# A 16-batch attention and FFN kernel: transposing x on TensorE instead of by DMA

## The chip, the cores and the metric

One Trainium2 chip, one of its cores. The metric is the device time of one execution in microseconds (us); lower is better. The engines are TensorE (PE in the profile, PEld for its weight loads), VectorE (DVE), ScalarE (ACT), GpSimd (POOL) and SyncE (SP), which here issues every DMA.

## The reference

The input x has 16 batches of 1024 tokens with 256 channels. Each batch goes through a block of Nystrom attention (16 heads of 16 channels, 64 landmarks, each the mean of 16 tokens) and a routed FFN. Cut to what matters here:

```python
x = x + layernorm(attn(layernorm(x), w_qkv, w_proj))
x = x + layernorm(ffn(layernorm(x), ...))

# attn, with xn = layernorm(x)
Q, K, V = split(xn @ w_qkv)                 # 1024 tokens x 256 each
Q_l, K_l = means of Q, K over 16 tokens     # 64 landmarks
k1 = softmax(Q @ K_l.T); k2 = softmax(Q_l @ K_l.T); k3 = softmax(Q_l @ K.T)
SV = (k1 @ iterative_inv(k2)) @ (k3 @ V)    # six iterations
out = SV @ w_proj

# ffn: losses of 8 experts choose one expert per batch
base = xn2 @ W_base + b_base
a = relu(xn2 @ Wa_down[idx] + ba_down[idx]); adapter = a @ Wa_up[idx] + ba_up[idx]
```

The projections need the normed x with its channels on the partitions, that is transposed: x arrives with tokens on the partitions.

## The kernel before

The kernel runs the 16 batches one after the other in `body(b, more)`, written once for each engine; each engine works through its own list, and semaphores tie the lists together. The FFN of batch b-1 is woven into the attention of batch b. `more` is true for all batches but the last. There is no scheduler: the order on each engine is the order of the code.

**x of the next batch.** While batch b is in its middle, x of batch b+1 (`xin`, 128 partitions x 8 token tiles x 256) is normed by GpSimd. ScalarE writes the fp16 high half over it (`halves1`, signal `xhi`), GpSimd the fp16 low half (L485, signal `xlo`); both lie in `xin16`. Then SyncE issues two DMA transposes (L374; L343 for batch 0), which write `xT`: both halves of all eight token tiles, 32 blocks of 128x128. The signal is `xt_in`. TensorE also multiplies `xin16` with a small pooling matrix (`pool_tokens`, L799, 32 matmuls of 8 columns) into a PSUM bank named `pl`; ScalarE (`pooled`, L573) and VectorE (`pooled`, L1362) make the high and low half of the landmark tokens `xlT` of it.

**The PSUM ring.** Attention uses three banks, `ringA`, in turn. `USES_A` lists the uses of a batch in their order, such as `("pk", k)` for a projection or `("pr", k)` for the output projection; use n takes bank n mod 3, and `get` makes TensorE wait until the reader of the use three places earlier is done (`freed[...]`). `AHEAD` names the kinds that already belong to the next batch. The list is filled up with `pad` to a multiple of three.

**The boundary between two batches.** On TensorE: the output projection of batch b, tiles 0 and 1 (`pr`, L1041), the last attended values (`attend(b, 3)`, L1011), `pool_tokens(b + 1)`, tiles 2 and 3 of the output projection; then `project(b + 1)` with its first projections `pk` (`three`, L778: six matmuls to a bank). ScalarE copies each `pr` bank to `ao`, which lies in `QS` (`attn_out`, L648). VectorE finishes `attended` (L1518), for which tiles 2 and 3 of the output projection wait, then `pooled`, then the statistics of `ao`.

**After it.** ScalarE and VectorE write the halves of each `pk` bank to `stage` (L582, L1370). SyncE copies them to `KS` and `QS` with 48 small DMAs a batch (L394), then issues the fold rows (L398, `QlB<-F3T`), for which the first scores of kernel 3 wait (`scores3`, L941). SyncE's other work at the boundary: storing batch b-1 (L363), x for the residual (L358) and, when `pl` is full, x of batch b+2 into `xin` (L383).

**A model for the new part.** The FFN side already transposes on TensorE: `transpose2` (L1052) writes four 128x128 blocks, matmuls against an identity, into one bank of `ringF`, and ScalarE copies each bank to `x2T` (`transposed2`, L661).

Of the kernel before, what the change touches and what calls it, by code (L numbers as in the profile page):

```python
# [17 lines left out]
F16 = mybir.dt.float16  # L18
# [17 lines left out]
def first(batch):  # L36

    return isinstance(batch, int) and batch == 0


def sandwich_kernel(nc, x, w_qkv, w_proj, W_base, b_base, Wd1, bd1, Wd2, bd2, Wa_down, ba_down, Wa_up, ba_up, out):
    B, N, C = x.shape
# [21 lines left out]
    with ctx:  # L64
        def sb(name, shape, dt=F32):
            return ctx.enter_context(nc.sbuf_tensor(name, shape, dt))

        def sig(name, per_batch, unit=1):
            return Signal(ctx.enter_context(nc.semaphore(name)), per_batch, unit)
# [43 lines left out]
        vtmp = sb("vtmp", [P, 4, T])  # L113
        xT = sb("xT", [P, T, 2, KC, P], F16)
        xlT = sb("xlT", [P, 2, KC, M], F16)
# [64 lines left out]
        USES_A += [("s1", k) for k in range(8)] + [("ss", 1)] + [("s1", k) for k in range(8, 16)]  # L180
        USES_A += [("pr", 0), ("pr", 1), ("pl", 0), ("pr", 2), ("pr", 3)]
        AHEAD = ("pl",)
        USES_F = ([("x2h", k) for k in range(4)] + [("x2l", k) for k in range(4)] + [("xs", 0), ("h", 0)]
# [50 lines left out]
        xlo = sig("xlo", 2)  # L234
        xt_in = sig("x_transposed", 2, 16)
        xl_hi = sig("xl_hi", 1)
# [86 lines left out]
        def _(sp):  # L323
# [15 lines left out]
            load(f_bb, b_base.rearrange("(a c) -> a c", a=1))  # L339
            def first_transposes():  # L340
                for g in range(2):
                    sp.wait_ge(xlo.sem, xlo.at(0, g + 1))
                    sp.dma_start_transpose(xT[:, 4 * g:4 * g + 4, :, :, :].rearrange("p t a k n -> p (t a k) n"),  # L343
                                           xin16[:, 4 * g:4 * g + 4, :].rearrange("p t c -> p (t c)")).then_inc(xt_in.sem, 16)

            first_transposes()
            sp.wait_ge(s_setp.sem, POOL_CONSTS)
# [16 lines left out]

            def transposes(b):
                if not first(b):
                    sp.wait_ge(full["pk"].sem, full["pk"].at(b - 1, 8))
                    sp.sem_inc(s_apart, 1)
                    sp.wait_ge(full["pv"].sem, full["pv"].at(b - 1, 4))
                    sp.sem_inc(s_apart, 1)  # L370
                for g in range(2):
                    sp.wait_ge(xlo.sem, xlo.at(b, g + 1))
                    sp.sem_inc(s_apart, 1)
                    sp.dma_start_transpose(xT[:, 4 * g:4 * g + 4, :, :, :].rearrange("p t a k n -> p (t a k) n"),  # L374
                                           xin16[:, 4 * g:4 * g + 4, :].rearrange("p t c -> p (t c)")).then_inc(xt_in.sem, 16)

            def body(b, more):
                if more:
                    sp.wait_ge(full["pl"].sem, full["pl"].at(b, 1))
                    sp.sem_inc(s_apart, 1)  # L380
                    sp.wait_ge(xt_in.sem, xt_in.at(b, 2))
                    sp.sem_inc(s_apart, 1)
                    sp.dma_start(xin[:, :, :], tok(x[b + 1, :, :])).then_inc(x_in.sem, 16)  # L383
# [18 lines left out]
                sp.dma_start(QS[96:128, :, :], F1T.unsqueeze(1).to_broadcast([4 * PAIRS, PAIRS, N])).then_inc(fold1.sem, 16)  # L402
                if more:
                    transposes(b + 1)
                if not first(b):
# [152 lines left out]
        def _(act):  # L558
# [12 lines left out]

            def pooled(b):
                A(xlT[:, 0, :, :], take(b, "pl", 0)[:, 0:P].rearrange("p (k m) -> p k m", k=KC), ACT.Copy)\  # L573
                    .then_inc(xl_hi.sem, 1)

# [103 lines left out]
            def body(b, more):  # L679
# [45 lines left out]
                if more:  # L725
                    pooled(b + 1)
                attn_out(b, (2, 3))

            halves1(0, (0, 1))
            pooled(0)  # L730
            body(0, True)
# [14 lines left out]
        def _(pe):  # L746
# [43 lines left out]

            def pool_tokens(b):

                pe.wait_ge(xhi.sem, xhi.at(b, 2))
                pe.wait_ge(xlo.sem, xlo.at(b, 2))
                ps = get(b, "pl", 0)
                for k in range(KC):
                    for t in range(T):
                        for h in range(2):
                            ins = MM(ps[:, k * M + 8 * t:k * M + 8 * t + 8],  # L799
                                     xin16[:, t, h * C + k * P:h * C + (k + 1) * P], pool16[:, :],  # L800
                                     start=h == 0, stop=h == 1)
                done(ins, "pl")

# [27 lines left out]
            def tokens(b, ks):  # L831

                for k in ks:
                    j, h = k // 2, k % 2
                    c0 = (C if j < 2 else 0) + (j % 2) * P
                    ps = get(b, "pk", k)
                    if k == 0 and first(b):
                        pe.wait_ge(freed["pl"].sem, freed["pl"].at(0, 1))
                    done(three(ps[:, :], lambda a, kc: wqkv[:, a, kc, c0:c0 + P],
                               lambda a, kc: xT[:, 4 * h:4 * h + 4, a, kc, :]), "pk")  # L840

            def project(b):
                pe.wait_ge(xt_in.sem, xt_in.at(b, 2))
                tokens(b, range(4))
                pe.wait_ge(freed["pl"].sem, freed["pl"].at(b, 1))
                for kind, c0 in (("kl", C), ("ql", 0)):
                    ps = get(b, kind, 0)
                    for g in range(2):
                        ins = three(ps[:, g * M:(g + 1) * M], lambda a, kc: wqkv[:, a, kc, c0 + g * P:c0 + (g + 1) * P],
                                    lambda a, kc: xlT[:, a, kc, :])  # L850
                    done(ins, kind)
                for k in range(4):
                    ps = get(b, "pv", k)
                    for i in range(2):
                        t = 2 * k + i
                        ins = three(ps[:, i * C:(i + 1) * C], lambda a, kc: xT[:, t, a, kc, :],
                                    lambda a, kc: wqkv[:, a, kc, 2 * C:3 * C])
                    done(ins, "pv")
                landmark_stacks(b)
# [275 lines left out]
            def body(b, more):  # L1135
# [80 lines left out]
                if more:  # L1216
                    pool_tokens(b + 1)
                output_projection(b, (2, 3))

            pool_tokens(0)  # L1220
            pe.wait_ge(s_set.sem, DVE_SETUP)
# [21 lines left out]
        def _(dve):  # L1243
# [324 lines left out]
            def body(b, more):  # L1568
                ffn = not first(b)
                staged(b, range(4))  # L1570
                landmarks(b)
# [72 lines left out]
                attended(b, 3)  # L1644
                if more:
                    pooled(b + 1)
                statistics(b, 1, ao, freed["pr"], 2)

            pooled(0)
            body(0, True)  # L1650
# [41 lines left out]
```

## Time and profile before

| | |
|---|---|
| median of three runs | 2356.33 us (2356.12 to 2360.24) |
| the profiled execution's own time | 2356.12 us |
| its span, first to last instruction | 2354.4 us |
| TensorE busy | 2091.9 us, 89% |
| VectorE busy | 1480.7 us, 63% |
| ScalarE busy | 930.2 us, 40% |
| GpSimd busy | 675.1 us, 29% |
| DMA queue of SyncE, share of 16 engines | 22.4% |

The busy shares say which engine is nearest to its limit on average. What a wait or an instruction at one place is worth is read from the timeline of that place. The batches follow each other at about 137 us: the first `pk` matmul of one batch starts at 1158.34 us, of the next at 1295.04 us.

### The profile page before, as it was taken

The numbers are of one execution on the slowest core, as the hardware profiler recorded it, in microseconds if no ns is written. First come the engines' busy times: TensorE is split into PE (matmuls) and PEld (weight loads), VectorE is DVE, ScalarE is ACT, GpSimd is POOL, SyncE is SP. The second block draws the span as 40 slices with busy tenths as digits, with TensorE's granted clock in tenths as the row PEclk, the third lists the DMA queues.
The fourth block names the chain that finished last, engine by engine and source line by source line (L and its number), as shares of the span: only waits on it lengthen the run. The fifth ranks groups of instructions, "written<-read, shape, count | busy, mean of one in ns | idle before, by whom it ended". The sixth has DMA issues, their size and how long they took to land.

```text
span 2354.4 us, 60990 instructions
## 1 busy us (share of the span) xinstructions
PE 2091.9 (89%) x26095; PEld 1366.3 (58%) x26095; DVE 1480.7 (63%) x3341; ACT 930.2 (40%) x1618; POOL 675.1 (29%) x902
## 2 busy tenths in 40 slices
PE   1589999989999999999999999999999999999955
PEld 1264755647475565747556574756657475665724
DVE  5366667675766667576676757666675766666531
ACT  1234344353434435344443534434353443435220
POOL 2113132231513233151322315132231514223051
PEclk9989999999999999999999999999999999999978
DMA  3322121131412113141211314121131412112010
GB/s 79 92 48 72 30 76 44 25 103 29 109 29 75 44 22 107 29 108 29 77 43 31 98 29 109 29 79 41 32 96 29 109 29 82 40 38 71 11 36 18
DMA packets 166422, 134.06 MB, mean 57 GB/s; under 512 B 86476, under 2 KB 137173, under 8 KB 166135
## 3 DMA queue, kind: packets, MB, share of 16 engines
q1 hardware_dynamic: 166152, 130.17, 22.4%
q8 instruction: 205, 3.36, 0.6%
q14 instruction: 65, 0.53, 0.1%
HBM read 36.99 MB, written 16.78 MB: 23 GB/s over the span
## 4 chain that ended last, share of the span: by engine, by line
PE 66%; DVE 13%; SPq 8%; ACT 5%; issue 4%; POOL 2%; DMA 1%; DVEq 1%; POOLq 0%; ACTq 0%
PE NS L874 11%; PE ringF L1090 10%; SPq L394 8%; PE ringF L1075 7%; PE ringA L778 7%; PE KV L955 5%; PE ringA L1041 5%; PE ringF L1123 3%; PE ringA L917 3%; DVE stage L1511 3%; PE ringA L941 2%; PE ringF L778 2%; PE ringF L1125 2%; ACT E L638 2%; PE ringF L1071 2%
## 5 line engine op out<-in xcount | busy, mean ns | idle before, releaser
L1090 PE MATMUL ringF<-x,H 128*128 128x257 f16 x1536 | 260.9, 273 | 0.0
L1435 DVE TENSOR_REDUCE mx<-ringA 128x8 f32<-128x512 f32 x256 | 175.3, 685 | 115.4 <-PE ringA L917 115.3
L1090 PE MATMUL ringF<-H 128*128 128x128 f16 x1536 | 233.3, 220 | 1.4 <-DVE H L1522 1.4
L630 ACT ACTIVATE E<-ringA,score_scale 128x512 f32<-128x512 f32 x256 | 175.2, 686 | 119.1 <-PE ringA L941 119.1
L778 PE MATMUL ringA<-xT,wqkv 128*128 128x512 f16 x768 | 179.3, 384 | 30.5 <-DMA KS<-KS 14.0
L1488 DVE SCALAR_TENSOR_TENSOR X<-X,NS 128x320 f32<-128x320 f32 x160 | 77.9, 487 | 180.8 <-PE NS L874 175.7
L1075 PE MATMUL ringF<-wd,x2T 128*128 128x512 f16 x768 | 189.6, 383 | 0.0
L638 ACT ACTIVATE E<-ringA,score_scale 128x512 f32<-128x512 f32 x256 | 158.6, 684 | 76.1 <-PE ringA L972 76.1
L450 POOL TENSOR_SCALAR vtmp<-mv,eps_ffn 128x8 f32<-128x8 f32 x16 | 5.1, 316 | 626.0 <-DVE mv L1267 626.0
L1421 DVE TENSOR_REDUCE mx<-ringA 128x1 f32<-128x512 f32 x256 | 161.6, 682 | 26.8 <-PE ringA L908 25.6
L450 POOL TENSOR_SCALAR vtmp<-mv,eps_ln 128x8 f32<-128x8 f32 x32 | 10.0, 314 | 577.1 <-DVE mv L1267 563.2
L643 ACT ACTIVATE T<-NS 128x320 f32<-128x320 f32 x160 | 66.4, 436 | 250.5 <-DVE Bc L1481 248.5
L1090 PEld LDWEIGHTS ringF<-H 128*128 128x128 f16 x1536 | 140.4, 98 | 25.7 <-issue 3.0
L1370 DVE TENSOR_TENSOR stage<-ringA,stage 128x512 f16<-128x512 f32 x128 | 87.9, 691 | 100.2 <-ACT stage L582 99.9
L485 POOL TENSOR_TENSOR xin<-xtmp,xin 128x1024 f16<-128x1024 f32 x32 | 70.5, 2203 | 275.1 <-ACT xin L570 275.1
L778 PEld LDWEIGHTS ringA<-xT,wqkv 128*128 128x128 f16 x768 | 71.9, 98 | 127.0 <-issue 35.2
L666 ACT ACTIVATE H<-ringF 128x512 f16<-128x512 f32 x128 | 76.4, 597 | 161.7 <-PE ringF L1075 161.7
L1090 PEld LDWEIGHTS ringF<-x,H 128*128 128x128 f16 x1536 | 128.8, 98 | 6.2
L908 PE MATMUL ringA<-KS,QlB 96*128 96x512 f16 x256 | 94.4, 399 | 40.8 <-DVE stage L1370 26.9
L874 PEld LDWEIGHTS NS<-X 64*64 64x64 f32 x3072 | 111.1, 135 | 29.2 <-issue 28.1
L874 PE MATMUL NS<-X 64*64 64x80 f32 (+1 forms) x3072 | 125.7, 230 | 0.6 <-DVE X L1488 0.6
L1522 DVE SCALAR_TENSOR_TENSOR H<-ringF,H 128x512 f16<-128x512 f32 x128 | 87.5, 684 | 60.3 <-ACT H L666 60.2
(248 smaller groups left out, 4494.4 us busy)
## 6 DMA issues: line engine op xcount, KB each, us to landing
KS<-stage SPq DMA_DIRECT2D x384, 64.0 KB, 2.0
QS<-stage SPq DMA_DIRECT2D x384, 64.0 KB, 2.0
xin<-in_L_attn_x_dram SPq DMA_DIRECT2D x16, 1024.0 KB, 10.9
xres<-in_L_attn_x_dram SPq DMA_DIRECT2D x16, 1024.0 KB, 8.0
out_dram<-yout SPq DMA_DIRECT2D x16, 1024.0 KB, 5.5
QS<-LB SPq DMA_DIRECT2D x16, 512.0 KB, 4.4
E<-in_L_attn_w_qkv_dram SPq DMA_DIRECT2D x1, 768.0 KB
E<-in_L_ffn_Wd_dram SPq DMA_DIRECT2D x2, 256.0 KB
```

The costliest lines, as they stand in the source:

```text
L394: sp.dma_start(S[32 * a:32 * a + 32, 4 * (j % 2) + q, :], stage[32 * q:32 * q + 32, j % 2, part, :]).then_inc(stk[j].sem, 16)
L630: A(E[:, k % ESLOTS, :], ps[:, :], ACT.Exp, scale=score_scale[:, 0:1]).then_inc(freed["s3"].sem, 1)
L638: A(E[:, k % ESLOTS, :], ps[:, :], ACT.Exp, scale=score_scale[:, 0:1]).then_inc(freed["s1"].sem, 1)
L778: ins = MM(dst, left(a, k), right(c, k), start=n == 0, stop=n == 3 * KC - 1)
L874: ins = MM(dst[r, :], left[r, p, :], right(r, e, p), start=True, stop=True)
L908: done(MM(ps[:, :], QlB[0:96, p, :], KS[0:96, p, h * HALF:(h + 1) * HALF], start=True, stop=True), "m3")
L955: ins = MM(KV[32 * j:32 * j + 32, (2 * g + i) * P:(2 * g + i + 1) * P], onesf[:, :] if i else V[:, t, p, :], E[:, k % ESLOTS, j * P:(j + 1 ...
L1041: ins = MM(ps[:, i * C:(i + 1) * C], svT[:, kc, t * P:(t + 1) * P], wproj[:, kc, :], start=kc == 0, stop=kc == KC - 1)
L1075: ins = MM(ps[:, :], x2T[:, a, kc, t * P:(t + 1) * P], wd1[:, c, kc, :], start=False, stop=n == 5)
L1090: ins = MM(dst, H[:, a, t, own], src, start=first and i == 0, stop=last and i >= 4, skip_group_check=True)
L1421: V_.reduce_max(mx3[:, k // 2, k % 2:k % 2 + 1], take(b, "m3", k)[:, :], AX.X).then_inc(freed["m3"].sem, 1)
L1435: V_.reduce_max(mx1[:, t, 8 * h:8 * h + 8], take(b, "m1", k)[:, :].rearrange("p (a m) -> p a m", a=8), AX.X)\
```

## The change

The two DMA transposes are gone. Each batch's `xin16` is transposed by TensorE: 16 matmuls against the identity for the high half (`xTh`, four banks of `ringA`), 16 for the low half (`xTl`, four banks). ScalarE copies the eight banks to `xT`, which gets the layout that `x2T` has. The high half stands on TensorE where `pool_tokens` stood, the low half and then the pooling behind the last output projection. ScalarE copies in the same order; VectorE makes its half of `xlT` after the statistics of `ao` and not ahead of them. `project` now waits for the eight copies. The load of x into `xin` waits for `pl` alone.

```diff
-        xT = sb("xT", [P, T, 2, KC, P], F16)
+        xT = sb("xT", [P, 2, KC, N], F16)
...
-        USES_A += [("pr", 0), ("pr", 1), ("pl", 0), ("pr", 2), ("pr", 3)]
-        AHEAD = ("pl",)
+        USES_A += [("pr", 0), ("pr", 1)] + [("xTh", k) for k in range(4)] + [("pr", 2), ("pr", 3)]
+        USES_A += [("xTl", k) for k in range(4)] + [("pl", 0)]
+        AHEAD = ("xTh", "xTl", "pl")
...   # SyncE
-                for g in range(2):
-                    sp.wait_ge(xlo.sem, xlo.at(b, g + 1))
-                    sp.sem_inc(s_apart, 1)
-                    sp.dma_start_transpose(xT[:, 4 * g:4 * g + 4, :, :, :].rearrange("p t a k n -> p (t a k) n"),
-                                           xin16[:, 4 * g:4 * g + 4, :].rearrange("p t c -> p (t c)")).then_inc(xt_in.sem, 16)
...
                     sp.wait_ge(full["pl"].sem, full["pl"].at(b, 1))
                     sp.sem_inc(s_apart, 1)
-                    sp.wait_ge(xt_in.sem, xt_in.at(b, 2))
-                    sp.sem_inc(s_apart, 1)
                     sp.dma_start(xin[:, :, :], tok(x[b + 1, :, :])).then_inc(x_in.sem, 16)
...   # ScalarE
+            def transposed1(b, part):
+                kind = ("xTh", "xTl")[part]
+                for k in range(4):
+                    A(xT[:, part, k // 2, (k % 2) * HALF:(k % 2 + 1) * HALF], take(b, kind, k)[:, :], ACT.Copy)\
+                        .then_inc(freed[kind].sem, 1)
+                if part:
+                    A(xlT[:, 0, :, :], take(b, "pl", 0)[:, 0:P].rearrange("p (k m) -> p k m", k=KC), ACT.Copy)\
+                        .then_inc(xl_hi.sem, 1)
...
                 attn_out(b, (0, 1))
                 if more:
-                    pooled(b + 1)
+                    transposed1(b + 1, 0)
                 attn_out(b, (2, 3))
+                if more:
+                    transposed1(b + 1, 1)
...   # TensorE
+            def transpose1(b, part):
+                ready, kind = ((xhi, "xTh"), (xlo, "xTl"))[part]
+                pe.wait_ge(ready.sem, ready.at(b, 2))
+                for k in range(4):
+                    ps = get(b, kind, k)
+                    c0 = part * C + (k // 2) * P
+                    for i in range(4):
+                        ins = MM(ps[:, i * P:(i + 1) * P], xin16[:, 4 * (k % 2) + i, c0:c0 + P], ident[:, :], start=True, stop=True)
+                    done(ins, kind)
+                if part:
...   # the pooling matmuls of pool_tokens, unchanged
...
             def project(b):
-                pe.wait_ge(xt_in.sem, xt_in.at(b, 2))
+                pe.wait_ge(freed["xTh"].sem, freed["xTh"].at(b, 4))
+                pe.wait_ge(freed["xTl"].sem, freed["xTl"].at(b, 4))
...
                 attend(b, 3)
                 if more:
-                    pool_tokens(b + 1)
+                    transpose1(b + 1, 0)
                 output_projection(b, (2, 3))
+                if more:
+                    transpose1(b + 1, 1)
```

TensorE at the boundary between the third and the fourth batch, before (the number at a bank's name is its place in the ring; `xin` is the normed x of the next batch, `QS`, `stage` and `wproj` belong to the ending one):

```order
L1041 MATMUL ringA2<-wproj,stage 128x256 x4
L1041 MATMUL ringA0<-wproj,stage 128x256 x4
L1011 MATMUL KV<-E,Yblk 32x512 x4
L799 MATMUL ringA1<-pool16,xin 128x8 x32
L1041 MATMUL ringA2<-wproj,stage 128x256 x4
L1041 MATMUL ringA0<-wproj,stage 128x256 x4
L778 MATMUL ringA0<-xT,wqkv 128x512 x6
```

and in the changed kernel, at the same place:

```order
L1032 MATMUL ringA0<-wproj,stage 128x256 x4
L1002 MATMUL KV<-E,Yblk 32x512 x4
L784 MATMUL ringA1<-ident,xin 128x128 x4
L784 MATMUL ringA2<-ident,xin 128x128 x4
L784 MATMUL ringA0<-ident,xin 128x128 x4
L784 MATMUL ringA1<-ident,xin 128x128 x4
L1032 MATMUL ringA2<-wproj,stage 128x256 x4
L1032 MATMUL ringA0<-wproj,stage 128x256 x4
L784 MATMUL ringA1<-ident,xin 128x128 x4
L784 MATMUL ringA2<-ident,xin 128x128 x4
...
L791 MATMUL ringA2<-pool16,xin 128x8 x32
L763 MATMUL ringA0<-xT,wqkv 128x512 x6
```

Four banks of transposes stand where the pooling stood, four more and the pooling between the last output projection and the first projection (two of these four are left out above). The second `pr` pair now takes its banks from the second and third transpose, and the first projection follows the pooling.

VectorE at the same boundary, before:

```order
L1518 TENSOR_TENSOR stage<-stage,KV 128x512
L1362 TENSOR_TENSOR xlT<-ringA1,xlT 128x128
L1261 BN_STATS stats<-QS 128x6 x8
L1267 BN_AGGR mv<-stats 128x2 x8
L1370 TENSOR_TENSOR stage<-ringA0,stage 128x512
```

and in the changed kernel:

```order
L1512 TENSOR_TENSOR stage<-stage,KV 128x512
L1255 BN_STATS stats<-QS 128x6 x8
L1261 BN_AGGR mv<-stats 128x2 x8
L1356 TENSOR_TENSOR xlT<-ringA2,xlT 128x128
L1364 TENSOR_TENSOR stage<-ringA0,stage 128x512
```

The low half of `xlT` moves behind the statistics, directly ahead of the first `stage`.

## Rows read from the trace of the kernel before

**Rows 1.** The page: TensorE's busy time, and granted clock in 40 slices.
```profile
PE 2091.9 (89%) x26095; PEld 1366.3 (58%) x26095; DVE 1480.7 (63%) x3341; ACT 930.2 (40%) x1618; POOL 675.1 (29%) x902
...
PEclk9989999999999999999999999999999999999978
```

**Rows 2.** The page: the chain that ended last, by engine.
```profile
PE 66%; DVE 13%; SPq 8%; ACT 5%; issue 4%; POOL 2%; DMA 1%; DVEq 1%; POOLq 0%; ACTq 0%
```

**Rows 3.** The view of tile xT: its DMA transposes, duration in ns min/median/max.
```profile
L374 SPq DMA_TRANSPOSE xT<-xin x30: 1572/1926/2990, 152.8 to 2067.9; - x30
...
DMA to landing us min/median/max: 4.2/4.6/6.1
```

**Rows 4.** TensorE's waits: who for whom, us in total, times, longest.
```profile
PE ringA L778 <- ACT QS L648: 11.7, 15, 0.8
```

**Rows 5.** Timeline of SyncE's queue, 1150 to 1310 us: start, length, what.
```profile
1156.82 1.24 SPq L383 DMA_DIRECT2D xin<-in_L_attn_x_dram  x1
1162.54 16.47 SPq L394 DMA_DIRECT2D KS<-stage  x24
...
1195.30 0.65 SPq L398 DMA_DIRECT2D QlB<-F3T  x1
...
1236.52 12.43 SPq L374 DMA_TRANSPOSE xT<-xin  x2
```

**Rows 6.** Timeline at the boundary of two batches; in brackets idle before, and releaser.
```profile
1152.90 0.95 PE L799 MATMUL ringA<-pool,xin 128*128 128x8 f16 x32
1153.10 0.69 DVE L1518 TENSOR_TENSOR stage<-stage,KV 128x512 f32<-128x512 f32 x1
1153.85 3.72 PE L1041 MATMUL ringA<-wproj,stage 128*128 128x256 f32 x16
...
1157.60 0.60 ACT L648 ACTIVATE QS<-ringA 128x512 f32<-128x512 f32 x1 [1.13 <-PE ringA L1041]
...
1158.34 5.34 PE L778 MATMUL ringA<-xT,wqkv 128*128 128x512 f16 x24 [0.78 <-ACT QS L648]
```

**Rows 7.** Timeline, the first projections of the following batch.
```profile
1295.04 5.12 PE L778 MATMUL ringA<-xT,wqkv 128*128 128x512 f16 x23 [0.78 <-ACT QS L648]
```

**Rows 8.** Timeline, transposes of the FFN side and ScalarE's copies of them.
```profile
1184.44 0.61 PE L1052 MATMUL ringF<-ident,x 128*128 128x128 f16 x8
1184.87 4.42 ACT L661 ACTIVATE x2T<-ringF 128x512 f16<-128x512 f32 x8 [2.28 <-PE ringF L1052]
...
1185.52 0.89 PE L1052 MATMUL ringF<-ident,x 128*128 128x128 f16 x8 [0.25 <-ACT x2T L661]
```

**Rows 9.** Timeline, first maxima and first scores of kernel 3.
```profile
1175.49 0.59 PE L908 MATMUL ringA<-KS,QlB 96*128 96x512 f16 x2
...
1197.47 0.40 PE L941 MATMUL ringA<-QlB,KS 112*128 112x128 f16 x4 [0.35 <-DMA QlB<-F3T]
```

**Rows 10.** DMA: the load of xin (median landing), and landing of L394's DMAs.
```profile
xin<-in_L_attn_x_dram SPq DMA_DIRECT2D x16, 1024.0 KB, 10.9
...
DMA to landing us min/median/max: 1.9/2.0/5.2
```

**Rows 11.** Timeline of TensorE, the last batch but one, then the last.
```profile
2050.14 0.62 PE L929 MATMUL ringA<-ident,F 128*32 128x128 f16 x8 [0.29 <-DVE F L1447]
2099.17 1.06 PE L1011 MATMUL NS<-E,Yblk 128*32 128x512 f32 x8
2186.53 0.62 PE L929 MATMUL ringA<-ident,F 128*32 128x128 f16 x8 [0.29 <-DVE F L1447]
2235.55 1.06 PE L1011 MATMUL NS<-E,Yblk 128*32 128x512 f32 x8
```

**Rows 12.** Timeline, the first projections of the first batch.
```profile
77.54 8.15 PE L778 MATMUL ringA<-xT,wqkv 128*128 128x512 f16 x24 [14.02 <-DMA KS<-KS]
```

**Rows 13.** Windows of 1 us: busy PE, PEld, DVE, ACT, POOL; granted clock, DMA share, GB/s.
```profile
1322.00:1323.00 1.00, 0.78 (x7) 0.59 (x8) 1.00 (x3) 0.83 (x3) 0.00 (x0) 0.65 0.47 115
...
1325.00:1326.00 1.00, 1.00 (x11) 0.70 (x8) 0.69 (x1) 0.79 (x3) 0.00 (x0) 0.64 0.51 125
```

More of the change, by code:

```diff
@@ L234, in sandwich_kernel @@
         xlo = sig("xlo", 2)
-        xt_in = sig("x_transposed", 2, 16)
         xl_hi = sig("xl_hi", 1)
@@ L339, in _ @@
             load(f_bb, b_base.rearrange("(a c) -> a c", a=1))
-            def first_transposes():
-                for g in range(2):
-                    sp.wait_ge(xlo.sem, xlo.at(0, g + 1))
-                    sp.dma_start_transpose(xT[:, 4 * g:4 * g + 4, :, :, :].rearrange("p t a k n -> p (t a k) n"),
-                                           xin16[:, 4 * g:4 * g + 4, :].rearrange("p t c -> p (t c)")).then_inc(xt_in.sem, 16)
-            first_transposes()
             sp.wait_ge(s_setp.sem, POOL_CONSTS)
@@ L363, in store @@
                 sp.dma_start(tok(out[b, :, :]), yout[:, :, :]).then_inc(y_out.sem, 16)
-            def transposes(b):
-                if not first(b):
-                    sp.wait_ge(full["pk"].sem, full["pk"].at(b - 1, 8))
-                    sp.sem_inc(s_apart, 1)
-                    sp.wait_ge(full["pv"].sem, full["pv"].at(b - 1, 4))
-                    sp.sem_inc(s_apart, 1)
-                for g in range(2):
-                    sp.wait_ge(xlo.sem, xlo.at(b, g + 1))
-                    sp.sem_inc(s_apart, 1)
-                    sp.dma_start_transpose(xT[:, 4 * g:4 * g + 4, :, :, :].rearrange("p t a k n -> p (t a k) n"),
-                                           xin16[:, 4 * g:4 * g + 4, :].rearrange("p t c -> p (t c)")).then_inc(xt_in.sem, 16)
             def body(b, more):
@@ L379, in body @@
                     sp.wait_ge(full["pl"].sem, full["pl"].at(b, 1))
-                    sp.sem_inc(s_apart, 1)
-                    sp.wait_ge(xt_in.sem, xt_in.at(b, 2))
                     sp.sem_inc(s_apart, 1)
@@ L402, in body @@
                 sp.dma_start(QS[96:128, :, :], F1T.unsqueeze(1).to_broadcast([4 * PAIRS, PAIRS, N])).then_inc(fold1.sem, 16)
-                if more:
-                    transposes(b + 1)
                 if not first(b):
@@ L570, in halves1 @@
                     A(xin16[:, 4 * g:4 * g + 4, 0:C], xtmp[:, :, :], ACT.Copy).then_inc(xhi.sem, 1)
-            def pooled(b):
-                A(xlT[:, 0, :, :], take(b, "pl", 0)[:, 0:P].rearrange("p (k m) -> p k m", k=KC), ACT.Copy)\
-                    .then_inc(xl_hi.sem, 1)
+            def transposed1(b, part):
[6 more added lines that the diff above has]
+                        .then_inc(xl_hi.sem, 1)
             def staged(b, js):
@@ L725, in body @@
                 if more:
-                    pooled(b + 1)
+                    transposed1(b + 1, 0)
                 attn_out(b, (2, 3))
+                if more:
+                    transposed1(b + 1, 1)
             halves1(0, (0, 1))
-            pooled(0)
+            for part in range(2):
+                transposed1(0, part)
             body(0, True)
@@ L789, in get @@
                 return bank(kind, k)
[L791 to L802, printed above, removed]
+            def transpose1(b, part):
[8 more added lines that the diff above has]
+                if part:
+                    ps = get(b, "pl", 0)
+                    for k in range(KC):
+                        for t in range(T):
+                            for h in range(2):
+                                ins = MM(ps[:, k * M + 8 * t:k * M + 8 * t + 8],
+                                         xin16[:, t, h * C + k * P:h * C + (k + 1) * P], pool16[:, :],
+                                         start=h == 0, stop=h == 1)
+                    done(ins, "pl")
             def landmark_stacks(b):
@@ L835, in tokens @@
                     c0 = (C if j < 2 else 0) + (j % 2) * P
-                    ps = get(b, "pk", k)
-                    if k == 0 and first(b):
-                        pe.wait_ge(freed["pl"].sem, freed["pl"].at(0, 1))
+                    ps = get(b, "pk", k) if k else bank("pk", 0)
                     done(three(ps[:, :], lambda a, kc: wqkv[:, a, kc, c0:c0 + P],
-                               lambda a, kc: xT[:, 4 * h:4 * h + 4, a, kc, :]), "pk")
+                               lambda a, kc: xT[:, a, kc, h * HALF:(h + 1) * HALF]), "pk")
             def project(b):
-                pe.wait_ge(xt_in.sem, xt_in.at(b, 2))
+                pe.wait_ge(freed["xTh"].sem, freed["xTh"].at(b, 4))
+                pe.wait_ge(freed["xTl"].sem, freed["xTl"].at(b, 4))
                 tokens(b, range(4))
@@ L855, in project @@
                         t = 2 * k + i
-                        ins = three(ps[:, i * C:(i + 1) * C], lambda a, kc: xT[:, t, a, kc, :],
+                        ins = three(ps[:, i * C:(i + 1) * C], lambda a, kc: xT[:, a, kc, t * P:(t + 1) * P],
                                     lambda a, kc: wqkv[:, a, kc, 2 * C:3 * C])
@@ L1216, in body @@
                 if more:
-                    pool_tokens(b + 1)
+                    transpose1(b + 1, 0)
                 output_projection(b, (2, 3))
-            pool_tokens(0)
+                if more:
+                    transpose1(b + 1, 1)
+            for part in range(2):
+                transpose1(0, part)
             pe.wait_ge(s_set.sem, DVE_SETUP)
@@ L1569, in body @@
                 ffn = not first(b)
+                pooled(b)
                 staged(b, range(4))
@@ L1644, in body @@
                 attended(b, 3)
-                if more:
-                    pooled(b + 1)
                 statistics(b, 1, ao, freed["pr"], 2)
-            pooled(0)
             body(0, True)
```

## The prediction, made before the changed kernel was run

> **What bounds the kernel now.** I read the page's first lines, then the chain, then who waits for `xT`, then the timeline of one boundary between two batches. TensorE is busy 89% of the span at almost full granted clock [rows 1], and two thirds of the chain that ended last are TensorE's [rows 2]. The rest is short waits between engines, and SyncE's run of small DMAs, 8% of the chain: 48 issues from 1162.54 to 1195.2 us, then the fold rows, which release the first scores of kernel 3 after TensorE had waited 0.35 us for them [rows 5, 9]. So between a batch's first projection and its first scores, TensorE and SyncE need about the same time, and both start from that first projection. Whatever delays it delays the whole batch; whatever happens on SyncE before it costs nothing while it stays ahead.
>
> The next question is whether anything waits for the DMA transposes. Of the transposes for the batch that starts at 1295.04 us the first is issued at 1236.52 and the last by 1248.95 us; a transpose lands 4.6 us after its issue (median, 6.1 at most) [rows 3, 5, 7]. `xT` is complete some 40 us before its first reader. That reader, L778, waits at each of the 15 boundaries for something else, 0.78 us for ScalarE's copy of the last `pr` bank [rows 4, 6]. The removed work is hidden.
>
> It could still slow its neighbours while it runs. The last batch is the control: no further x is transposed there. From the fold transpose (L929) to the first attended values (L1011), the stretch in which the transposes run, the last batch but one takes 2099.17 - 2050.14 = 49.03 us with them, the last batch 2235.55 - 2186.53 = 49.02 us without [rows 11]. They cost their neighbours nothing.
>
> **Part 1: DMA transposes and their waits removed.** Worth 0 by the above. SyncE's next step after them is a store that is ready only 40 us later, so an earlier SyncE has nothing earlier to issue.
>
> **Part 2: the high half, 16 matmuls in four banks ahead of `pr` 2 and 3.** They stand where the pooling stood, at 1152.90 us. Before, `pr` 2 starts at 1153.85, just behind VectorE's `attended`, which ends at 1153.79 [rows 6]: the pooling's 0.95 us was hidden by it. Now `pr` 2 takes the bank of the second transpose, so it waits for ScalarE's second copy. The prices are those of the same work on the FFN side [rows 8]: from a bank's first matmul to its copy 1184.87 - 1184.44 = 0.43 us; copies that follow each other 4.42 / 8 = 0.55 us apart; one copy of this shape 0.60 us [rows 6]; from its end to the next matmul 1185.52 - 1185.47 = 0.05 us. The second copy therefore ends at 1152.90 + 0.43 + 0.55 + 0.60 = 1154.48, and `pr` 2 starts at about 1154.55: 0.70 us later. The other transposes fit: the fourth needs the first's bank, free at 1153.95, and `pr` 3 starts 1.9 us behind `pr` 2 anyway.
>
> **Part 3: the low half and the pooling behind `pr` 3.** ScalarE copies `pr` 3 and then four transposed banks back to back. TensorE is ahead of it: its four matmuls for a bank take about 0.3 us [rows 8], ScalarE's copy 0.55, and with three banks the fourth transpose may start when the first copy is done, one copy ahead of its need. So the end is ScalarE's: before, `pk` 0 started 0.14 us after the copy of `pr` 3 (1158.20, then 1158.34); now it starts as long after a copy that is four places later, 4 x 0.55 = 2.2 us. The pooling (0.95 us) starts when the second of these copies is done, with 1.1 us of copies left, and lies beside them; its bank is read by `pk` 2, two projections later.
>
> **Part 4: what is moved past.** VectorE makes its half of `xlT` behind the statistics, at about 1161.6 us, and `pk` 2, which needs the bank, comes no earlier than 1164: 2 us of cover; if it were gone, the 0.3 us instruction would be paid. The load of x into `xin` was issued at 1156.82 after SyncE's store and residual load; it now waits for `pl`, full at about 1161, and takes 1.24 us to issue, till 1162.3 [rows 5]. Queued behind it on SyncE are the 48 small DMAs, whose first would come at 1162.54 + 2.9 = 1165.4: 3 us of cover. In the DMA queue the load lands later than before by at most 4.2 us (10.9 us after its issue [rows 10], 1167.7 before), so more of it lies beside the first small DMAs. The first twelve are needed by the first maxima at 1175.49 + 2.9 = 1178.4; they are issued by 1165.4 + 12 x 0.69 = 1173.7 (16.47 us for 24 [rows 5]); with the usual landing of 2.0 us they are there at 1175.7, with the slowest seen, 5.2 us [rows 10], half a microsecond late. I take 0, and up to 1 us a batch for the upper end. The new wait at the head of `project` holds the whole batch behind it; parts 2 and 3 are its price. ScalarE's eight copies (4.4 us) lie all at the boundary, where it had gaps of over 1 us.
>
> **The new layout of `xT`.** The moving operand becomes one run of 512 columns in place of four of 128. No row shows the new form with the same weights. The old form takes 5.34 / 24 = 0.22 us for 512 columns [rows 6], which is a column per cycle at 2.4 GHz (0.213 us): nothing is left to gain, and a plain run of columns gives no reason for a loss. I take 0.
>
> **First and last batch.** The first batch's transposes need 8 x 0.55 = 4.4 us of ScalarE; TensorE sat idle for 14.02 us before its first projection, until the copy of a constant in `KS` had landed [rows 12], which does not hang on x. Cost 0. The last batch has nothing ahead. That leaves 15 boundaries.
>
> **Sum.** 15 x (0.70 + 2.2) = 43.5 us. The profiled execution took 2356.12 us (span 2354.4 and 1.7 around it), 0.2 us under the median, so the forecast is 2356.1 + 43.5 = 2399.6, say 2400 us, 1.8% slower.
>
> Bounds of the sum. Below: ScalarE is no limit at all; then part 2 costs 0 (0.98 us of matmuls in place of the 0.95 of the pooling) and part 3 TensorE's own 0.95 + 0.95 less the 0.78 us wait that it replaces, 1.1 us, in all 17 us: 2373. Above: matmuls and copies of a bank never overlap, (0.43 + 0.60) x 4 + 0.95 less 0.78, and part 2's 0.70: 5.0 us, 75 us in all: 2431.
>
> The Trainium skill gives a time for one 128x128 transpose on each path ("VectorE: DVE Perf Modes", The three transpose paths): 390 ns on TensorE, 1309 ns through the DMA crossbar, and advises TensorE where PSUM will do. By the 390 ns figure, as an estimate, 32 transposes a batch would take 12.5 us and the kernel about 2540 us. Eight of them in 0.61 us [rows 8] say otherwise: they pipeline, and 390 ns is the latency of one. The advice itself compares durations and not what is hidden.
>
> **Rivals.**
> (a) ScalarE keeps up and only TensorE's own time counts: 2373 us. Against it: its copies back to back take 0.55 us a bank beside 0.3 on TensorE. The point that decides is whether L778's first matmul waits for ScalarE's fourth copy of the low half.
> (b) The clock falls at the boundary. The granted clock went to half, 1.2 GHz, in the middle of FFN transposes near 1322.3 us and stayed there for 3.4 us (four windows, the first and last shown, the two between at 0.50: 0.70 + 2 + 0.72) [rows 13]; TensorE had been mixing single matmuls, waits for VectorE and short transposes. The same happened in four other batches in that stage. The new boundary has such a mixture too, and what follows it is dense. Half the clock for 3.4 us costs at most 1.7 us: at all 15 boundaries 25 us more, 2425 us. Against it: the stretch is short, fp32 output projections of 3.7 us stand in its middle, and at 1184 to 1190 the same kind of transposes ran at full clock. The Trainium skill's "TensorE: Matmul & The Clock Gate" (Part 4, PE-mode transpose) says that the gate does not open for transposes as it does for other matmuls. Here they are ordinary matmuls against an identity; rows 13 show only that such a stretch can end in a fall.
> (c) The transposes by DMA do hold the batch up: faster. Their 12.43 us between first and last issue [rows 5] would then leave the path and 2.9 come in: 15 x 9.5 = 143 us less, 2213 us. It decides if `xT` lands later than the last `pr`; it lands 40 us before. The Trainium skill's advice above is in line with this case.
> (d) Matmuls and copies don't overlap, or the load of `xin` delays the small DMAs: 2415 to 2431 us.
>
> **Chances.** Forecast (2385 to 2412) 70%; (a) 9%; (b), wholly or at some boundaries, 14%; (c) 2%; (d) 4%; 1% for no change by something unseen. The range of 8 in 10 goes from 2382 to 2420. About 0.2%, 5 us, is what a measurement can tell from no change; all but (c) and the last lie far above: faster 0.02, same 0.02, slower 0.96.
>
> **What would show it.** In the changed kernel's timeline: `pr` 2 starts about 1.65 us after the first high transpose, released by ScalarE's copy of `xT` (part 2). The first L763 matmul starts 2.9 us later after `attend` than before, also released by ScalarE, with five copies 0.55 us apart before it and the pooling done (part 3). The pitch of the batches grows by 2.9 us, from about 137 to about 140, and the distance from first projection to first scores stays at 39.2 us (part 4). If that distance grows, the load or the DMAs behind it matter; if the projections after the boundary last longer at a granted clock of 0.5, it is (b). The forecast fails if the first projection is released by anything but ScalarE.

## The result, and the profile after

The changed kernel takes 2398.11 us (median of 4 runs, 2394.52 to 2401.6), the kernel before 2356.22 us (4 runs): the ratio is 1.0176, 95% interval 1.0163 to 1.0188. It is 41.9 us slower; 43.5 had been forecast. The two profiled spans, 2354.4 and 2396.9 us, lie 42.5 us apart; the accounting below is for these.

The page of the changed kernel, busy times and chain, beside [rows 1, 2]:

```profile
span 2396.9 us, 62050 instructions
...
PE 2142.2 (89%) x26607; PEld 1403.2 (59%) x26607; DVE 1480.8 (62%) x3341; ACT 995.4 (42%) x1746; POOL 661.0 (28%) x902
...
PE 67%; DVE 13%; SPq 6%; ACT 6%; issue 3%; POOL 2%; DMA 1%; DVEq 1%; POOLq 0%; ACTq 0%
```

TensorE has the added 512 matmuls, ScalarE 128 copies and 65 us. That says what was added, not what it costs: the cost stands in the timeline of the boundary, here the one that answers to [rows 6]. The columns are start, length, engine, line, output and inputs, in brackets the idle time before and its releaser.

```profile
1170.06 0.84 PE L784 MATMUL ringA<-ident,xin 128*128 128x128 f16 x12
...
1170.49 2.06 ACT L552 ACTIVATE xT<-ringA 128x512 f16<-128x512 f32 x4 [0.73 <-PE ringA L784]
...
1171.72 3.69 PE L1032 MATMUL ringA<-wproj,stage 128*128 128x256 f32 x16 [0.18 <-ACT xT L552]
...
1175.45 0.60 ACT L630 ACTIVATE QS<-ringA 128x512 f32<-128x512 f32 x1 [1.13 <-PE ringA L1032]
1175.94 2.06 ACT L552 ACTIVATE xT<-ringA 128x512 f16<-128x512 f32 x4
...
1177.08 0.96 PE L791 MATMUL ringA<-pool,xin 128*128 128x8 f16 x32
...
1178.13 0.37 SPq L362 DMA_DIRECT2D xin<-in_L_attn_x_dram  x1
1178.15 5.34 PE L763 MATMUL ringA<-xT,wqkv 128*128 128x512 f16 x24
```

`pr` 2 starts 1171.72 - 1170.06 = 1.66 us behind the first transpose, released by ScalarE; before, it stood 0.95 us behind the pooling. Then ScalarE copies `pr` 3 and four transposed banks without a gap, until 1178.00, and the first projection follows at 1178.15, with nothing shown as its wait. The load of x is issued 0.02 us before that.

To see where the 42.5 us lie, I cut each batch at its first projection, first scores of kernel 3, fold transpose, first attended values and first output projection, and took the mean over batches 1 to 14 of both timelines (us):

| stretch | before | after | difference |
|---|---|---|---|
| first projection to first scores | 39.03 | 39.26 | +0.23 |
| first scores to fold transpose | 31.22 | 31.23 | +0.01 |
| fold transpose to attended values | 49.08 | 49.08 | 0.00 |
| attended values to output projection | 7.65 | 7.65 | 0.00 |
| output projection to next first projection | 10.10 | 12.74 | +2.64 |

The boundary is 2.64 us longer in every batch, to within 0.01. Fifteen of them are 39.7 us, and the two stretches behind it add 14 x 0.24 = 3.4. The last batch from its first projection to the end takes 239.5 us in place of 237.5: +2.0. Batch 0 takes 120.15 us to batch 1 in place of 120.25, although its boundary has grown as the others have: 2.7 us came back there. With 0.1 us at the start the sum is 42.5.

The 0.23 us have a mark in the granted clock. Between 190 and 2240 us it fell to half (1.2 GHz) 5 times in the kernel before and 13 times after, always at the same place, after the thin stretch of maxima in which TensorE waits for VectorE, 25 to 27 us behind the first projection. These are counts of one profiled execution each. Over all executions the mean granted clock overlaps: 0.963 to 0.982 in the 33 of the kernel before, 0.963 to 0.978 in the 12 of the changed one. So 13 against 5 is not to be taken for the usual difference of the two kernels. Windows of 1 us of the changed kernel (columns as in [rows 13]):

```profile
1203.00:1204.00 1.00, 0.78 (x2) 0.10 (x1) 1.00 (x3) 0.00 (x0) 1.00 (x1) 0.77 0.31 76
1204.00:1205.00 1.00, 1.00 (x8) 0.74 (x8) 1.00 (x2) 0.00 (x0) 0.63 (x1) 0.50 0.52 127
1205.00:1206.00 1.00, 1.00 (x9) 0.58 (x8) 0.81 (x3) 0.90 (x2) 0.00 (x0) 0.50 0.34 84
1206.00:1207.00 1.00, 1.00 (x9) 0.55 (x6) 0.65 (x1) 0.79 (x3) 0.00 (x0) 0.53 0.47 117
```

The load of `xin` got easier for SyncE. It now lands 6.8 us after its issue (10.9 before, [rows 10]), and the issue takes 0.37 us where it took 1.24:

```profile
xin<-in_L_attn_x_dram SPq DMA_DIRECT2D x16, 1024.0 KB, 6.8
...
1182.35 15.60 SPq L373 DMA_DIRECT2D KS<-stage  x24
1198.15 16.01 SPq L373 DMA_DIRECT2D QS<-stage  x24
1214.27 0.63 SPq L377 DMA_DIRECT2D QlB<-F3T  x1
```

From the first projection to the issue of the fold rows it is 1214.27 - 1178.15 = 36.12 us here, 1195.30 - 1158.34 = 36.96 in [rows 5, 6]. That pair overstates it: the mean over batches 1 to 14 is 36.41 us against 36.56, and single batches lie between 35.8 and 37.7 us in both kernels.

### The profile page after: what moved, and what is told of

It is laid out like the page before. It is cut to its first block, busy times and chain, and to the rows that moved or that the text cites. A ratio compares the mean times of both kernels' runs of the same rounds, so it can differ in the third digit from the quotient of the medians.

```text
span 2396.9 us, 62050 instructions
## 1 busy us (share of the span) xinstructions
PE 2142.2 (89%) x26607; PEld 1403.2 (59%) x26607; DVE 1480.8 (62%) x3341; ACT 995.4 (42%) x1746; POOL 661.0 (28%) x902
## 4 chain that ended last, share of the span: by engine, by line
PE 67%; DVE 13%; SPq 6%; ACT 6%; issue 3%; POOL 2%; DMA 1%; DVEq 1%; POOLq 0%; ACTq 0%
PE NS L865 10%; PE ringF L1081 10%; PE ringA L763 8%; PE ringF L1066 7%; SPq L373 6%; PE KV L946 5%; PE ringA L1032 5%; PE ringF L1114 3%; PE ringA L908 2%; DVE stage L1505 2%; PE ringA L932 2%; PE ringF L763 2%; PE ringF L1116 2%; ACT E L620 2%; PE ringF L1062 2%
## 5 line engine op out<-in xcount | busy, mean ns | idle before, releaser
L899 PE MATMUL ringA<-KS,QlB 96*128 96x512 f16 x256 | 101.1, 427 | 38.2 <-DVE stage L1364 24.9
```

The lines of the kernel that those rows point to most:

```text
L899: done(MM(ps[:, :], QlB[0:96, p, :], KS[0:96, p, h * HALF:(h + 1) * HALF], start=True, stop=True), "m3")
```

## The experiments

The confidence intervals are those of the ratio to the kernel before, run beside each. "Boundary" is the last stretch of the table above.

### Was the removed work really hidden?

The kernel before without the DMA transposes of batches 1 to 15:

```diff
-                if more:
-                    transposes(b + 1)
...
-                    sp.wait_ge(xt_in.sem, xt_in.at(b, 2))
+                    sp.wait_ge(xt_in.sem, xt_in.at(0, 2))
```

(and the same wait in `project`).

> The kernel before, with the DMA transposes of batches 1 to 15 left out (all batches project the transposed x of batch 0). Theory, the removed transposes were hidden: same time as before, 2356 us within 5, and 10.10 us from the first output projection of a batch to the first projection of the next, as before. Rival, they held up the path or slowed their neighbours: clearly faster, by 12 us or more (0.8 us a batch), with a shorter stretch from the fold transpose to the first attended values than 49.03 us.

Measured: 2355.57 us, ratio 0.9996 (0.9987 to 1.0005). The boundary is 10.09 us, fold transpose to attended values 49.08: neither moved. The wait at the first projection is the same row as [rows 4], with other line numbers:

```profile
PE ringA L776 <- ACT QS L646: 11.7, 15, 0.8
```

So part 1 of the prediction, worth nothing, is shown directly; rival (c) is out.

### Who sets the start of the first projection: ScalarE or TensorE?

The changed kernel's timeline left this open. The chain of work that ended last goes through the pooling there:

```profile
1176.05 0.99 ACT xT L552 x2
1177.08 0.96 PE ringA L791 x32
1178.15 5.36 PE ringA L763 x24
```

The pooling ends at 1178.04 by its record, ScalarE's fourth copy at 1178.00. I expected a tie, and made three cuts, for half the pooling, for two of the copies, and for both:

```diff
-                            for h in range(2):
+                            for h in range(1):
...
-                                         start=h == 0, stop=h == 1)
+                                         start=True, stop=True)
```

```diff
-                    A(xT[:, part, k // 2, (k % 2) * HALF:(k % 2 + 1) * HALF], take(b, kind, k)[:, :], ACT.Copy)\
+                    w = 32 if part and k >= 2 and not first(b) else HALF
+                    A(xT[:, part, k // 2, (k % 2) * HALF:(k % 2) * HALF + w], take(b, kind, k)[:, 0:w], ACT.Copy)\
```

> The changed kernel with the pooling cut to its 16 matmuls of the high half (the low half of the landmark means is left out). Theory, at the first projection TensorE's pooling and ScalarE's fourth copy end within 0.1 us of each other: no gain, 2398 us, 12.74 us from the first output projection to the next batch's first projection. Rival, TensorE's pooling alone sets the start: 0.48 us a batch less, 12.26 us, 2391 us.

Measured: 2403.19 us, ratio 1.0198 (1.0184 to 1.0212), boundary 12.74 us, unchanged. The time is 5 us above the changed kernel's, but the profiled execution took 2398.89 us, as the changed kernel's did, so the trace doesn't hold the difference and its cause stays open. In the timeline a wait has appeared that was not there before:

```profile
1317.05 0.56 PE L791 MATMUL ringA<-pool,xin 128*128 128x8 f16 x16
...
1318.12 2.10 PE L763 MATMUL ringA<-xT,wqkv 128*128 128x512 f16 x9 [0.51 <-ACT xT L552]
```

> The changed kernel with ScalarE's last two copies of the low half cut from 512 to 32 columns from batch 1 on (the rest of those two blocks stays that of batch 0). Theory of the tie: no gain, 2398 us, 12.74 us at the boundary. Rival, ScalarE's copies alone set the start, as the prediction had it: they take some 0.7 us less, so 12.0 us at the boundary and 2388 us.

Measured: 2396.29 us, ratio 1.0171 (1.0157 to 1.0185), boundary 12.48 us, 0.26 less. The first projection now starts 0.81 us behind the pooling's first matmul, not 1.07, and waits for nobody:

```profile
1315.89 0.96 PE L792 MATMUL ringA<-pool,xin 128*128 128x8 f16 x32
...
1316.70 1.67 PE L764 MATMUL ringA<-xT,wqkv 128*128 128x512 f16 x7
```

> Both cuts together: half the pooling and the two short copies. Theory of the tie: only now the boundary shortens, by about 0.45 us to 12.3 us, 2391 us. If either engine alone set the start, this shows no more than the one of the two single cuts that gained. In all of these runs the stretch from a batch's first projection to its first scores of kernel 3 should be 38.6 us in batches without a fall of TensorE's granted clock and about 39.2 us in those with one.

Measured: 2388.81 us, ratio 1.0138 (1.0123 to 1.0154), boundary 12.09 us, 0.65 less. The pooling starts at 1313.11 us there and the first projection at 1313.53:

```profile
1313.11 0.56 PE L792 MATMUL ringA<-pool,xin 128*128 128x8 f16 x16
1313.53 2.75 PE L764 MATMUL ringA<-xT,wqkv 128*128 128x512 f16 x12
```

So it is no tie. ScalarE's fourth copy sets the start, as the prediction had it, and the pooling would set it 0.26 us earlier; the pooling in its turn starts when its bank is free, at 1177.08, just behind ScalarE's second copy. Cutting the copies alone gains those 0.26 us, cutting the pooling alone gains nothing, both gain 0.65. The chain had named the wrong one of two that lie a quarter of a microsecond apart: a matmul's end is modelled, and the pooling's hid ScalarE's. The expectation that the first stretch is 38.6 us without a fall and 39.2 with one was only half right; see the section on filling.

### Is the first projection's start on the path of the whole batch?

This asks for a version better than both kernels. In the kernel before, the first projection waits 0.78 us for the copy of `pr` 3, whose bank it takes [rows 4, 6]. One of the ring's two pads, moved, gives it the bank of `pr` 2:

```diff
-        USES_A += [("pr", 0), ("pr", 1), ("pl", 0), ("pr", 2), ("pr", 3)]
+        USES_A += [("pad", 0), ("pr", 0), ("pr", 1), ("pl", 0), ("pr", 2), ("pr", 3)]
```

> The kernel before with one of the two pads of the ring's list moved from its end to the place ahead of the first output projection, so that a batch's first projection takes the bank of the third output projection and not of the fourth. Theory, the 0.78 us in which TensorE waits there for ScalarE's copy lies on the path of all batches: 15 x 0.78 = 12 us less, 2344 us, and 9.3 us from the first output projection to the first projection. Rival, what is gained there is lost in another wait before the first scores (SyncE's 48 small DMAs start from VectorE's halves of the first two projections and move with them, so I give this little): same as before, 2356 us.

Measured: 2346.22 us, ratio 0.9958 (0.9944 to 0.9971): 8.8 us faster, where 12 were expected. The boundary is 9.15 us, 0.95 less. The first projection starts ahead of ScalarE's last copy:

```profile
1151.94 5.34 PE L778 MATMUL ringA<-xT,wqkv 128*128 128x512 f16 x24
1152.14 0.60 ACT L648 ACTIVATE QS<-ringA 128x512 f32<-128x512 f32 x1 [1.13 <-PE ringA L1041]
```

The first stretch is 39.49 us, 0.46 more than before: its shortest value is 38.90 where it was 38.61, so a third of a microsecond waits further on, and the clock fell in more batches. What moves the first projection moves the batch, less what such waits take back.

### The same transposes away from the boundary

The list of uses and the code put all transposes of the next batch into the last round of the iterative inverse, the pooling back to its old place:

```diff
-        USES_A += [("s1", k) for k in range(8)] + [("ss", 1)] + [("s1", k) for k in range(8, 16)]
+        USES_A += [("s1", k) for k in range(8)] + [("xTh", k) for k in range(4)] + [("xTl", k) for k in range(4)]
+        USES_A += [("ss", 1)] + [("s1", k) for k in range(8, 16)]
...
+                    if more and k == 4:
+                        transpose1(b + 1, 0)
                     ns_second(b, k)
+                    if more and k == 4:
+                        transpose1(b + 1, 1)
```

> The changed kernel with all transposes and their copies moved away from the boundary into the last round of the iterative inverse (the high half before, the low half behind the second product of round 5); the pooling is back where it stood in the kernel before. Theory, the boundary's price is the copies' time in the open, and elsewhere only TensorE's own time counts: the boundary is back at 10.1 us, and the stretch from the fold transpose to the first attended values grows by TensorE's 32 x 0.06 = 2 us to about 51 us; 2356 + 15 x 2.0 = 2386 us. Rival, the copies delay the inverse's own copies or TensorE waits for banks there: 53 us or more in that stretch, no better than 2398 us.

Measured: 2450.19 us, ratio 1.0400 (1.0384 to 1.0415), 95 us slower than the kernel before beside it: a miss, by an oversight. The list now has no pads and the first projection takes the pooling's bank, whose last reader, VectorE's half of `xlT`, still stood behind the statistics. The timeline shows the wait and what followed, and the windows show why the projections after it took 6.85 us and not 5.34:

```profile
1204.87 6.85 PE L767 MATMUL ringA<-xT,wqkv 128*128 128x512 f16 x24 [2.53 <-DVE xlT L1371]
...
1203.00:1204.00 1.00, 0.00 (x0) 0.00 (x0) 0.85 (x3) 0.00 (x0) 0.00 (x0) 1.00 1.03 270
1204.00:1205.00 1.00, 0.13 (x1) 0.13 (x2) 0.72 (x9) 0.00 (x0) 0.24 (x1) 0.77 0.89 168
1205.00:1206.00 1.00, 1.00 (x3) 0.29 (x2) 0.00 (x0) 0.00 (x0) 0.82 (x2) 0.50 1.01 301
```

TensorE had stood idle for 2.53 us, the granted clock went to half, and dense work started on it: 1.5 us more, on top of the wait. Between 190 and 2240 us there are 24 falls, 9 of them at the 15 boundaries and the others in the maxima: the same wait stands at each boundary, but only at 9 did the clock fall behind it. This is the mechanism and the price of rival (b), in a kernel that has the idle time at the boundary. The next run put VectorE's instruction back ahead of the statistics:

```diff
                 attended(b, 3)
+                if more:
+                    pooled(b + 1)
                 statistics(b, 1, ao, freed["pr"], 2)
```

> The transposes in round 5 of the inverse as in the run before this one, but VectorE makes its half of the landmark tokens ahead of the statistics again, so that the first projection, which now takes the pooling's bank, doesn't wait for it (that wait was 2.53 us, and the clock fell behind it). Theory: boundary 9.15 us as in the kernel with the moved pad, the stretch from the fold transpose to the first attended values 52.1 us as measured, 39.0 us from first projection to first scores; 2356 + 15 x (3.05 - 0.95) = 2387 us. Rival, the falls of the clock came from the new place of the transposes and stay: two falls a batch and over 2400 us.

Measured: 2395.14 us, ratio 1.0169 (1.0153 to 1.0184). Boundary 9.15 us and 52.1 us in the inverse's stretch, both as expected; the first stretch is 39.52 us and not 39.0, with 12 falls, all in the maxima. That is where the missing 8 us are. Away from the boundary the transposes still cost 3.05 us: in the list of waits some 0.8 us a batch for ScalarE's copies, and about 2.2 that remain for TensorE's own matmuls. Both places are worse than a DMA that nobody waits for.

```profile
PE ringA L788 <- ACT xT L552: 12.3, 30, 0.7
```

### Filling the thin stretch

If the falls come from TensorE's waits among the maxima, work that nobody needs should stop them:

```diff
+                if k in (2, 3, 5, 6, 7, 8, 9):
+                    for _ in range(1):
+                        MM(KV[:, :], ident[:, :], wqkv[:, 0, 0, 0:HALF], start=True, stop=True)
                 ps = get(b, "m3", k)
```

> The changed kernel with seven matmuls a batch of 512 columns added on TensorE, ahead of the maxima of kernel 3 (2, 3 and 5 to 9), where it waits for VectorE; they write a free bank that nobody reads. Theory, TensorE's granted clock falls in 13 of 15 batches after that thin stretch, and each fall costs some 0.6 us: with the gaps filled most falls go, the stretch from first projection to first scores goes from 39.26 to about 38.7 us, and the time to about 2391 us. Rival, the falls cost nothing or don't come from the gaps: 2398 us and as many falls, or slower by up to 7 x 0.22 = 1.5 us a batch (2421 us) if the gaps were no gaps.

Measured: 2391.71 us, ratio 1.0153 (1.0139 to 1.0167), 6.4 us under the changed kernel's median; the two were measured apart, by the ratios it is 5.4 us, and the intervals of the ratios overlap a little, from 1.0163 to 1.0167. No fall at all between 190 and 2240 us. The mean clock of that window, 0.99 in the changed kernel, reads

```profile
190.00:2240.00 2050.00, 1943.04 (x24463) 1269.29 (x24462) 1325.81 (x3000) 906.96 (x1606) 581.85 (x782) 1.00 0.19 50
```

(the column behind the five engines). But the first stretch is 39.12 us, not 38.7. In most of the batches that are longer without a fall TensorE waits for SyncE:

```profile
1338.15 16.21 SPq L373 DMA_DIRECT2D QS<-stage  x24
1354.47 0.64 SPq L377 DMA_DIRECT2D QlB<-F3T  x1
...
1356.67 0.40 PE L935 MATMUL ringA<-QlB,KS 112*128 112x128 f16 x4 [0.53 <-DMA QlB<-F3T]
```

The scores come 2.2 us behind the issue of the fold rows, and that issue comes 35.8 to 37.9 us behind the first projection, as SyncE's 48 issues go. For most batches the stretch is the larger of the two: about 38.6 us by TensorE, about 39.25 with a fall, or SyncE's issue plus 2.2. That holds in the kernel before as well, where batch 3 had no fall and took 39.62, its fold rows being issued at 37.44. It doesn't explain batches 5, 6 and 13 of the filled kernel (39.80, 39.37 and 39.10 us, fold rows at 36.03, 36.80 and 36.51). There the first maxima waited 1.6 to 2.3 us, where in the short batches 7 and 14 they waited 0.8; what made them wait is not settled.

> The same with twelve such matmuls, two ahead of each of the maxima 5 to 10, which comes to TensorE about as busy as VectorE is slow there (0.23 + 0.44 us against 0.68). Theory: no falls in that stage, 2391 us or a little over. Rival as for seven; slower than 2398 us if the added matmuls delay the transposes of the FFN side.

This kernel adds twelve, `k in (5, 6, 7, 8, 9, 10)` and `range(2)`. Measured: 2399.18 us, ratio 1.0190 (1.0176 to 1.0204), no gain over the changed kernel's 1.0176. No falls either, but the shortest first stretch is 38.92 us and every batch pays for the matmuls that didn't fit.

> The kernel before with the moved pad and the seven added matmuls. If the falls of the clock in that stage can be filled away, the profile of the moved pad (8 falls between 190 and 2240 us, 39.49 us from first projection to first scores) should come down to about 38.9 us there: 2346 - 14 x 0.5 = 2339 us, the fastest of all. Rival: 2346 us, no change by the filling.

Measured: 2342.83 us, ratio 0.9948 (0.9935 to 0.9962), the fastest of all. No falls, first stretch 39.06 us in place of 39.49. Its interval overlaps that of the moved pad alone (0.9944 to 0.9971), so in time the filling is probable here, not proven; against the kernel before both are clearly faster.

## Why the prediction was right or wrong, step by step

- **The removed work was hidden:** right, shown by the kernel without it, and the control of the last batch had said so [rows 11].
- **Part 2, `pr` 2 later by 0.70 us:** measured 1.66 - 0.95 = 0.71. The prices taken from the FFN's transposes [rows 8] held.
- **Part 3, first projection later by 2.2 us more:** the mechanism was right, ScalarE's fourth copy, with the pooling only 0.26 us ahead of it. That isn't rival (a), as the pooling too waits for one of ScalarE's copies. The size was too large: the copies follow each other 0.49 us apart ((2.06 - 0.60) / 3), not 0.55. The FFN's row from which 0.55 came has a ring of two banks, in which every second copy comes 0.59 to 0.67 us behind the last. Measured: 1178.15 - 1176.05 - 0.14 = 1.96 us. In all 2.64 us a boundary, not 2.9: this is the term of the sum that was mis-sized.
- **Part 4, what is moved past, worth 0:** the cover held. The guess on the load of `xin` had the wrong sign: its issue takes 0.37 us, as it comes 4.9 us behind the residual load and not right behind it (it took 0.37 in the kernel before too, in the one batch, at 193.47 us, where neither the store nor the residual load precedes it), and it lands about 6.8 us behind the first projection, where it landed 9.4 behind it. SyncE's row of small DMAs is shorter by 0.8 us in the batch shown, but by 0.15 in the mean, so no gain for it is shown.
- **The new layout of `xT`, worth 0:** right. The first 24 projections take 5.34 us in both kernels.
- **"The distance from first projection to first scores stays":** missed by 0.23 us a batch. This is rival (b)'s mechanism at another place: the clock fell in the maxima of 13 batches in place of 5, not at the boundary. That the falls sit there and need TensorE's waits is shown by the filling. Whether the longer boundary makes them more frequent, and why, isn't: the stretch itself has the same instructions, and the counts are of one execution each. The falls of the changed kernel come 140 us apart, the pitch of the batches, one after the other from 224 to 1483 us. The kernel with the moved pad has nearly the pitch of the kernel before, 136.6 us and 137.1, and had 9 falls. I tried no kernel that changes the pitch alone.
- **15 boundaries and nothing else:** the boundary of batch 0 was counted like the others. It grew, but batch 0 gave 2.7 us back: its first 24 projections took 6.74 us in place of the 8.15 of [rows 12]. Of this, 2.0 us aren't the change's doing. Three kernels without transposes on TensorE in batch 0 (the one without DMA transposes, the moved pad, the moved pad with filling) took 7.16, 7.09 and 7.11 us for these projections, and the first of them reached batch 1 in 118.2 us, not 120.25. So the long first batch belongs to the one execution of the kernel before that was profiled; what is left, 0.7 us, is not explained. The last batch lost 2.0 us: 56.7 us of it were at half clock in place of 49.0. That too occurs without the change: the kernel with the moved pad took 239.0 us for it.
- **The sum:** 43.5 us forecast, 41.9 measured. 15 x 0.26 too much at the boundary, against 3.4 from the stretches behind it that were not in it, and first and last batch nearly even. That the total is closer than its terms is luck.

The first projections of batch 0 in the changed kernel, and below them in the kernel without DMA transposes:

```profile
77.68 6.74 PE L763 MATMUL ringA<-xT,wqkv 128*128 128x512 f16 x24 [11.76 <-DMA KS<-KS]
...
78.48 7.16 PE L776 MATMUL ringA<-xT,wqkv 128*128 128x512 f16 x24 [14.02 <-DMA KS<-KS]
```

The Trainium skill's 390 ns for a transpose on TensorE ("VectorE: DVE Perf Modes", The three transpose paths) is far from what a row of them costs here: 32 transposes with their copies added 2.64 us at the boundary and 3.05 in the inverse. The advice for TensorE, which is on rival (c)'s side, did not pay here: the step from the DMA to TensorE cost 41.9 us, as nothing had waited for the DMA. The Trainium skill's rule that the clock gate does not open for transposes as for other matmuls ("TensorE: Matmul & The Clock Gate", Part 4: PE-mode transpose) made falls at the boundary likely. In the changed kernel's windows none lies there in any of the 15; the rule is stated for the transpose mode, and these are plain matmuls against an identity.

## What to carry to other kernels

Before moving work from a hidden DMA to an engine, look for its reader's wait: where the reader waits for something else, and the data has been there for 40 us, there is nothing to gain. Price a bank-by-bank transpose by the slower of its two engines and by the place where the pair leaves the cover of other work. And where an engine's first instruction of a stage waits for a bank, count back the ring: one pad, moved, was worth 0.4% here.

## What the runs showed of the hardware

With seven unneeded matmuls of 512 columns a batch the kernel ran 5 to 6 us faster (ratio 1.0153 in place of 1.0176, the intervals overlapping a little), and TensorE's granted clock stayed at 2.4 GHz in the middle of the run: 13 falls went to none. By the two profiles, whose spans differ by 4.6 us, 4 us lie in the stretches from first projection to fold transpose and 2 in the last batch, less 1.6 lost up to the end of batch 0. Twelve such matmuls also stopped the falls and gained nothing. A single wait of 2.53 us ahead of dense work made that work 1.5 us longer where the clock fell behind it, at 9 of 15 boundaries. And a load of 1 MB took SyncE 0.37 us to issue, where it took 1.24 right behind two others of the same size.
